# Edge sums as jobs of a packed 128-edge tile and 128 nodes, on one Trainium2 core

### What is the reference?

```python
# layer one (x: 6250x256, edge_attr: 100000x256)
h = relu(layernorm(x))
agg = zeros_like(h).at[src].add(edge_attr)
h = concatenate([h, agg, attention(h, u) @ Wo.T + bo], axis=1)
x = x + relu(h @ W1.T + b1) @ W2.T + b2
# layer two
h = relu(layernorm(x))
ht = relu(h @ lW1 + lb1)
msg = sigmoid(exp(wp) * ht[src] + bp)
s = clip(segment_sum(msg, dst), 1e-6, 0.9999999)
c = (log(s / (1 - s)) - bp) / exp(wp)
bundle = concatenate([ht, c], axis=1) @ Wn + bn
x = x + h + relu(bundle / norm(bundle))
```

### What was edited?

Edges are cut into five groups of 20,000; the first goes by scatter, and there are nine sorted groups where there were seven. Sorted edges fill 157 tiles without padding. The work of TensorE is a list of 205 jobs per group (157 tiles and 48 tails), each a tile and a block of 128 nodes; the tile's place in a ring of 64 comes from a register, and so does VectorE's target in `agg`. The one-hot is now the stationary operand (128x128), the rows the moving one; `agg` is node-major. The columns of the sort are handled four at a time in five two-input VectorE operations whose innermost dimension is a pair; ScalarE has no part in them. The ring takes the space of `pre`, so `pre` goes to DRAM and back, and so does `ht`; the sums of layer two are transposed on TensorE in the last stage.

```diff
+SW = 128
+NWS = -(-N // SW)
-GROUPS = 4
+GROUPS = 5
 SPREAD = 1
...
-TILES = (EG + (P - 1) * NW) // P
+TILES = -(-EG // P)
+TAILS = NWS - 1
+JT = TILES + TAILS
+NLOC = 160
+RING = 64
 SLOTS, TB = 5, 4
...
+OHS = 12
+BATCH = 4
+BATCHES = COLS // BATCH
+COLUMN_OPS = 5
+LAG = 5
+LAST_STEP = 146
...
-        pre = sb("pre", [P, NW * CH])
-        ring = sb("ring", [P, BODY * D])
+        store = sb("store", [P, (NW + 2 * CHB) * CH])
...
+        def spread_over(budgets):
+            total = list(itertools.accumulate(budgets))
+            cuts = [0] + [sum(w <= WORK[-1] * c / total[-1] + 1e-6 for w in WORK) - 1 for c in total]
+            return [range(a, b) for a, b in zip(cuts, cuts[1:])]
+
+        HEADED = spread_over([0.95 if t < TAILS else 1.37 for t in range(LAST_STEP)])
+        PLAIN = spread_over([1.0] * LAST_STEP)
+        BLOCKS = spread_over([1.0] * EBLKS)
...
+        def steps(stage):
+            for g in STAGES[stage]:
+                for t in range(TILES):
+                    yield g, t
+            for t in range(TAILS):
+                yield STAGES[stage][-1] + 1, t
+
+        def jobs_at(stage, g, t):
+            jobs = []
+            if t < TAILS and g - 1 in STAGES[stage]:
+                jobs.append((g - 1, TILES + t))
+            if g in STAGES[stage]:
+                jobs.append((g, t))
+            return jobs
+
+        ORDER = [job for stage in range(2) for g, t in steps(stage) for job in jobs_at(stage, g, t)]
+        NTH = {job: n for n, job in enumerate(ORDER)}
+        JOBS1 = G1 * JT
...
+            def pre_store(n):
+                sp.wait_ge(s_pv, 2 + n + 1)
+                sp.dma_start(pre_dram[n], pre[:, n * CH:(n + 1) * CH]).then_inc(s_ps, 16)
...
+                sp.dma_start(ht_dram[bass.ds(n, 1)].rearrange("o p f -> (o p) f"), pre[:, bass.ds(n * CH, CH)]).then_inc(s_hs, 16)
+                    sp.dma_start(slot2k(ring, CHB + q), ht_dram[bass.ds(n, 1)].rearrange("o p f -> (o p) f")).then_inc(s_xl[q], 16)
...
+            def gathers(table_dram, g):
+                gp.wait_ge(s_dec, g + 1)
+                stage = 0 if g < G1 else 1
+                for t in range(TILES):
+                    at, done = g * TILES + t, 0
+                    old_g, old_t = divmod(at - RING, TILES)
+                    if at >= RING and old_g in STAGES[stage]:
+                        done = NTH[old_g, old_t + TAILS] + 1
+                    old = beat_of(g, t) - SLOTS
+                    if t % TB == 0 and old // BEATS in STAGES[stage]:
+                        done = max(done, NTH[old // BEATS, old % BEATS * TB] + 1)
+                    if done:
+                        gp.wait_ge(s_mm, done)
+                    gp.indirect_dma_start(out=store[:, at % RING * D:(at % RING + 1) * D], out_offset=None, in_=table_dram,
+                                          in_offset=bass.IndirectOffsetOnAxis(ap=idx_all[:, table(g, t, TILES)], axis=0)
+                                          ).then_inc(s_g[beat_of(g, t) % SLOTS], 16)
...
-            def column(sig, u):
...
-                ins = dve.scalar_tensor_tensor(out=ohr[K, s, :].rearrange("p (v r) -> p v r", v=2),
...
-                    ins = ts(mov[K, DPLACE[s], :], iota16[K, 0:TILES], c, None, ALU.is_equal)
+            def column_atom(sig, n):
+                batch, op = divmod(n, COLUMN_OPS)
+                at = sig * BATCHES + batch
+                b = at % 2
+
+                def pairs(tab, c0):
+                    t = tab[K, c0 + batch * BATCH:c0 + (batch + 1) * BATCH].rearrange("p (a i) -> p a i", i=2)
+                    return lambda width: t.unsqueeze(2).to_broadcast([KP, BATCH // 2, width, 2])
+
+                def grid(t, width):
+                    return t.rearrange("p (a n i) -> p a n i", a=BATCH // 2, i=2)
+
+                def numbers(width):
+                    return iota2[K, 0:width, :].unsqueeze(1).to_broadcast([KP, BATCH // 2, width, 2])
+
+                if op == 0:
+                    if at >= 2:
+                        dve.wait_ge(s_colmm, at - 1)
+                    dve.tensor_tensor(grid(tmov[K, b, :], TILES), numbers(TILES), pairs(ttab, 0)(TILES), ALU.is_equal)
+                elif op == 1:
+                    if at:
+                        dve.wait_ge(s_col, at)
+                    dve.tensor_tensor(grid(hits[K, :], P), numbers(P), pairs(rtab, 0)(P), ALU.is_equal).then_inc(s_hit, 1)
+                elif op == 2:
+                    dve.tensor_tensor(grid(jmov[K, b, :], JT), numbers(JT), pairs(jtab, 0)(JT), ALU.is_equal)
+                else:
+                    v = op - 3
+                    dve.wait_ge(s_hit, at + 1)
+                    r = dve.tensor_tensor(grid(ohr[K, b, v, :], P), grid(hits[K, :], P), pairs((v1, v2)[v], sig * COLS)(P), ALU.mult)
+                    if v:
+                        r.then_inc(s_col, 1)
...
+            def add_job(g, p):
+                n = NTH[g, p]
+                off = dve.value_load(off_all[0:1, table(g, p, JT)], min_val=0, max_val=(NWS - 1) * D)
+                to = agg[:, bass.ds(off, D)]
+                dve.wait_ge(s_mm, n + 1)
+                if n:
+                    dve.wait_ge(s_acc, n)
+                dve.tensor_tensor(to, pt[n % TB][:, 0:D], to, ALU.add).then_inc(s_acc, 1)
...
+            def tiles(stage):
+                for g, t in steps(stage):
+                    if t == 0 and g in STAGES[stage]:
+                        dve.wait_ge(s_off, g + 1)
+                    jobs, atoms = jobs_at(stage, g, t), atoms_at(stage, g, t)
+                    half = len(atoms) // 2 if len(jobs) == 2 else len(atoms)
+                    for a in atoms[:half]:
+                        sort_atom(g + 1, a)
+                    add_job(*jobs[0])
+                    for a in atoms[half:]:
+                        sort_atom(g + 1, a)
+                    if len(jobs) == 2:
+                        add_job(*jobs[1])
...
+            def columns(sig, batch):
+                at = sig * BATCHES + batch
+                b = at % 2
+                pe.wait_ge(s_col, at + 1)
+
+                def column(t, a, i):
+                    return t.rearrange("p (a n i) -> p a n i", a=BATCH // 2, i=2)[:, a, :, i]
+
+                for a in range(BATCH // 2):
+                    for i in range(2):
+                        mm(pS[:, 0:TILES], column(ohr[K, b, 0, :], a, i), column(tmov[K, b, :], a, i), False, False, True)
+                        r = mm(pS[:, NLOC:NLOC + JT], column(ohr[K, b, 1, :], a, i), column(jmov[K, b, :], a, i), False, False, True)
...
-            def tiles(group):
-                for tau in range(group * TILES, (group + 1) * TILES):
-                    b, j = tau // TB % SLOTS, tau % TB
-                    if j == 0:
-                        pe.wait_ge(s_g[b], (tau // BODY + 1) * (16 * TB))
-                    pe.wait_ge(s_oh, tau + 2)
-                    pe.wait_ge(s_acc, tau + 1)
-                    for m in range(KD):
-                        r = mm(pt[j][:, m * WIN:(m + 1) * WIN], ring_rows[:, b, j, m * P:(m + 1) * P], ohv[:, tau % OHR, :], True, True)
-                    r.then_inc(s_mm, 1)
-                    k = tile_job(tau)
-                    if k is not None:
-                        sort_job(k)
+            def sum_job(g, p):
+                n = NTH[g, p]
+                slot = pe.value_load(slot_all[0:1, table(g, p, JT)], min_val=0, max_val=(RING - 1) * D)
+                pe.wait_ge(s_oh, n + 1)
+                if n >= TB:
+                    pe.wait_ge(s_acc, n - TB + 1)
+                mm(pt[n % TB][:, 0:D], ohv[:, n % OHS, :], store[:, bass.ds(slot, D)], True, True).then_inc(s_mm, 1)
...
+            def sums_transpose(n):
+                if n >= 2:
+                    pe.wait_ge(s_v4, n - 1 + (n % CHB == 0))
+                for j in range(2):
+                    for k in range(KD):
+                        r = pe.transpose((pA, pB)[n % CHB % 2][:, k * WIN + j * P:k * WIN + (j + 1) * P],
+                                         agg[:, n * CH + j * D + k * P:n * CH + j * D + (k + 1) * P], ident[:, :])
+                r.then_inc(s_ft, 1)
```

More of the change, by code:

```diff
@@ L46 @@
 COLS = EG // KP
-TILES = (EG + (P - 1) * NW) // P
-SLOTS, TB = 5, 4
[L49 to L68, removed]
+TILES = -(-EG // P)
+TAILS = NWS - 1
+JT = TILES + TAILS
+NLOC = 160
+BOTH = NLOC + JT
+RING = 64
+SLOTS, TB = 5, 4
+BEATS = -(-TILES // TB)
+OHS = 12
+QUAD = 4
+SEGS = 7
+WSEG = NWS // SEGS
+SLOTW = 2
+BATCH = 4
+BATCHES = COLS // BATCH
+COLUMN_OPS = 5
+SCAN_ATOM = SEGS
+COUNT_ATOM = 2 * SEGS
+PLACE_ATOM = COUNT_ATOM + 2
+SLOT_ATOM = PLACE_ATOM + 9
+TREE_ATOM = SLOT_ATOM + -(-NWS // SLOTW)
+SPLIT_ATOM = TREE_ATOM + 8
+RANK_ATOMS = SPLIT_ATOM + 4
+FINAL_ATOM = RANK_ATOMS + BATCHES * COLUMN_OPS + 5
+ATOMS = FINAL_ATOM + 6
+LAG = 5
+LAST_STEP = 146
 CHB = 5
 CBODIES = NW // CHB
-VBIAS = 2048
-LOW = 4096
 EPS = 1e-5
 FMAX = 3.4028234663852886e38
[L75 to L78, removed]
+EB = 4
 EB = 4
@@ L159, in gnn_program @@
```

(144 more changed lines are left out.)

466 lines of the change are left out of this document (197 added, 269 removed).

### Where does the old version spend its time?

One profiled execution on the slowest core, in us unless ns is written; L12 is line 12 of the kernel. 1 busy time (PEld: TensorE's weight loads), 2 busy tenths in 40 slices (PEclk: granted clock), 3 DMA queues, 4 the chain that ended last, 5 costly groups with the idle time before them and its releaser, 6 DMA issues.

```text
span 3081.1 us, 48439 instructions
## 1 busy us (share of the span) xinstructions
PE 2359.3 (77%) x11631; PEld 1825.1 (59%) x11631; DVE 2368.9 (77%) x5518; ACT 1833.2 (59%) x4827; POOL 2044.2 (66%) x1876
## 2 busy tenths in 40 slices
PE   1469982888888888885767789888889887777653
PEld 1347761666666666664556566666667666565542
DVE  2776672999899989995654799899989996554555
ACT  0145552777677767771125777677759786665234
POOL 0588777777777777775642677777777777777000
PEclk9678995999999999998988899999999999999787
DMA  8888774333533343336844333533363336335212
GB/s 335 246 171 150 149 133 67 93 102 102 102 93 102 105 99 92 103 103 177 267 161 159 106 97 103 93 104 97 102 103 103 105 104 106 106 106 97 49 37 90
DMA packets 190961, 371.14 MB, mean 120 GB/s; under 512 B 33973, under 2 KB 119510, under 8 KB 188144
## 3 DMA queue, kind: packets, MB, share of 16 engines
q0 software_dynamic: 102144, 227.65, 33.2%
q1 hardware_dynamic: 56960, 85.94, 8.7%
q10 hardware_dynamic: 31600, 54.66, 5.0%
HBM read 290.16 MB, written 77.97 MB: 119 GB/s over the span
## 4 chain that ended last, share of the span: by engine, by line
PE 42%; DMA 26%; POOL 11%; issue 10%; DVE 4%; ACT 3%; another core or an unknown queue 1%; DVEq 1%; ACTq 1%; SPq 0%; POOLq 0%
PE bank L1265 40%; DMA ring<-g_table,idx_all 12%; DMA ring<-in_edge_attr,idx_all 9%; POOL ring L536 7%; DMA agg_copy<-agg 3%; POOL agg_copy L523 2%; DVE agg L1041 1%; DVEq L1034 1%; DMA msk<-agg_copy 1%; ACTq L717 1%; DMA cum<-agg_copy 1%; ACT ring L609 1%; ACT pre L627 1%; PE bank L1384 1%
## 5 line engine op out<-in xcount | busy, mean ns | idle before, releaser
L1265 PE MATMUL bank<-oh,ring 128*128 128x256 f32 x6160 | 1632.1, 396 | 318.5 <-DMA ring<-g_table,idx_all 156.4
L1265 PEld LDWEIGHTS bank<-oh,ring 128*128 128x128 f32 x6160 | 1098.4, 195 | 506.5 <-DMA ring<-g_table,idx_all 205.7
L1041 DVE TENSOR_TENSOR agg<-bank,agg 128x512 f32 x1540 | 1056.3, 686 | 264.2 <-PE bank L1265 236.7
L536 POOL DMA_INDIRECT ring<-g_table,idx_all x880 | 874.8, 994 | 278.5 <-issue 178.5
L536 POOL DMA_INDIRECT ring<-in_edge_attr,idx_all x660 | 678.2, 1028 | 200.9 <-issue 127.2
L702 ACT ACTIVATE oh<-dist 128x256 f32<-128x256 f32 x1540 | 579.7, 403 | 236.9 <-PE bank L1265 233.3
L983 DVE SCALAR_TENSOR_TENSOR ohr<-iota,sc 125x256 f16<-125x256 f16 x1400 | 665.6, 478 | 53.4 <-POOL agg L528 45.0
L694 ACT ACTIVATE dist<-iota,nloc_all 128x256 f32<-128x256 f32 x1540 | 657.1, 497 | 13.5 <-PE bank L1529 0.7
L649 ACT ACTIVATE smov<-iota,sc 125x220 f16<-125x220 f16 x560 | 255.7, 469 | 317.4 <-PE bank L1265 259.0
L523 POOL DMA_INDIRECT agg_copy<-agg x196 | 316.6, 1615 | 188.6 <-ACT agg L636 95.5
L1265 PE MATMUL bank<-mov,ohr 125*128 125x220 f16 x1680 | 297.8, 261 | 34.2 <-DVE mov L790 33.9
(11 more groups left out here) (205 smaller groups left out, 1764.5 us busy)
## 6 DMA issues: line engine op xcount, KB each, us to landing
agg_copy<-pre ACTq DMA_DIRECT2D x4, 6400.0 KB, 30.0
agg<-in_edge_attr SPq DMA_DIRECT2D x48, 512.0 KB, 4.3
ring<-in_x SPq DMA_DIRECT2D x72, 256.0 KB, 4.9
ring<-g_table,idx_all POOLq DMA_INDIRECT x880
msk<-agg_copy ACTq DMA_DIRECT2D x52, 256.0 KB, 4.0
cum<-agg_copy ACTq DMA_DIRECT2D x48, 256.0 KB, 4.3
ring<-in_edge_attr,idx_all POOLq DMA_INDIRECT x660
x_scratch<-ring SPq DMA_DIRECT2D x25, 256.0 KB, 3.6
```

Source lines behind the costliest of these rows:

```text
L536: gp.indirect_dma_start(out=ring_rows[:, b, j, :], out_offset=None, in_=table, in_offset=bass.IndirectOffsetOnAxis(ap=idx_all[:, table_at( ...
L1041: dve.tensor_tensor(to, pt[tau % TB][:, :], to, ALU.add).then_inc(s_acc, 1)
L1265: return pe.matmul(o, l, r, start=start, stop=stop, skip_group_check=skip)
```

### How long did it take before?

| what | value |
|---|---|
| time, median of 3 | 3081.34 us |
| profiled execution, its time / its span | 3082.89 us / 3081.1 us |
| PE (TensorE) busy | 2359.3 us, 77% |
| DVE (VectorE) busy | 2368.9 us, 77% |
| ACT (ScalarE) busy | 1833.2 us, 59% |
| POOL (GpSimd) busy | 2044.2 us, 66% |
| granted TensorE clock, mean | 0.923 |

### Did it help?

The edit cost 3.9% of the run time.

The changed kernel takes 3201.97 us, the median of 9 runs (3190.88 to 3209.25), against 3081.07 us before in the same runs: 1.0392 times as long, 95% interval 1.0373 to 1.041. It became slower by 3.9%.

What follows compares the result with a forecast made beforehand. VectorE was taken to bound the sorted groups. Edge stage +54 us, second stage -63, early scatter -74 and round trips with transposes some +20 gave about -63; leaning on overlap of short operations, it forecast 3,005 us, range 2,850 to 3,200.

Steps and rivals of the forecast that it cites:

- The sum: Sorted group: additions 86 us, sort batches 102, ranking 58, less a tenth for overlap, giving 221 us of VectorE time.
- A sorted group would take 221 us: Groups sorted beside their sums: VectorE's instruction time less a tenth is 221 us, above the gathers' 198 us.
- 0.15 us per operation of a batch: Sort: fixed cost of each of five operations in 40 batches, besides 0.6 ns per element; 102 us per group together.
- VectorE, busy 273.70 of 290 us, sets the pace already before: Sorted groups of the kernel before: VectorE leads; it still sets the pace after, at 221 us against 198 us.
- An unsorted group would go at the gathers' pace, 198 us: Group without a sort beside it, in the second stage: 157 gathers of 1.26 us set its time, 198 us.
- The tail jobs would cost 25 us per stage: End of the edge stage and of the second stage: the tail jobs add 25 us to each.
- Halved matmul passes are off the path: TensorE in the groups: passes fall from 880 to 410 per group, but off the path, so no gain was counted.
- The stages before were taken as 855 and 1,170 us: Edge stage and second stage of the kernel before: 855 and 1,170 us, the bases for changes of +54 and -63.
- the forecasts of 909 and 1,107 us: Edge stage: 4 x 221 + 25 = 909 us; second stage: 4 x 221 + 198 + 25 = 1,107 us.
- The round trips of `pre` and `ht` and the transposes cost some 20 us: Sending pre and ht to DRAM and back and transposing the sums adds some 20 us.
- The early scatter would lose 74 us, 36 issues of 2.08 us: Scatter at the start: 36 fewer issues of 2.08 us each take 74 us off.
- The strongest way to slower: paired broadcasts at 1.04 ns per element: Sort operations on VectorE: 47 us more per group, kernel near 3,380 us; no chance of its own, slower overall 0.33.

### Why was the prediction wrong?

The prediction was 3,005 us, faster, with 2,850 to 3,200 us as the range. Measured were 3201.97 us. The main cause of the slower kernel is the register load that goes with each of the 1,845 jobs, on VectorE for the target and on TensorE for the tile: with both replaced by constants the kernel took 3029.42 us, 173 us less, and 1.6% less than the kernel before. The sum had put this load at nothing.

- *A sorted group would take 221 us, the sum of VectorE's instructions less a tenth that overlaps.* This step failed. The instructions were sized well, rather too high: 205 additions of 426 ns are 87 us (86 forecast), 40 batches of the sort of 492 + 431 + 592 + 2 x 431 ns are 95 us (102 forecast), and the rest of a group, the ranking above all, is about 57 us (58 forecast). The forecast's 0.15 us per operation of a batch stands in no row of before; the operations of 512 and 820 elements of the changed kernel give 0.16 us. But the sum held only instructions, and no register load. The load is 0.30 us and 0.19 us of register work, which in the last group start 25 ns after the addition ahead of them, and the next addition waits for them. An addition of 0.42 us does not cover that. With two or more operations of the sort between two additions 38 ns are idle on the mean (700 to 1300 us); with none 379 ns, and the additions start 0.82 us apart. The changed kernel has 207 such pairs among 530 additions, the kernel before 12 among 451. Over all additions 179 ns are idle before one, 68 ns before the change. In the kernel before the load cost nothing; without it that kernel took 3080.14 us against 3078.5. Whether the longer addition or the sort work between additions kept it free there, no run parts. Measured was 232.5 us a group; without VectorE's load 218.0, without both loads 214.0. The sum was right, within 7 us, for a kernel without the loads.
- *VectorE, busy 273.70 of 290 us, sets the pace already before.* The chain of waits of the kernel before (followed back, at each step, to what released it; 600 to 1300 us) goes to TensorE's passes, the gathers' landings and their issue for 84%, and to VectorE for about 6%: VectorE was nearly full, but waited for tiles. The changed kernel has fewer gathers and half the passes per group; in its chain VectorE with its loads has about 55%, and the gathers have nothing.
- *An unsorted group would go at the gathers' pace, 198 us.* It took 210.5 us, and 195.3 without both loads: the load is the missing term here too.
- *The tail jobs would cost 25 us per stage.* From the last gather on they took 56.1 and 49.6 us, the last 48 additions alone 41 and 42. Here neither sort nor gather covers anything: an addition starts every 0.82 us, a job of TensorE every 0.86 to 0.89 us. Without both loads the tails took about 30 us, the last 48 additions 25 to 26; without VectorE's load alone still 53.1 and 49.4, without TensorE's alone 55.5 and 47.2. Either load by itself holds the tails up.
- *Halved matmul passes are off the path.* The chain of waits of the kernel before does not bear this out: 39.7% of it are TensorE's passes. What halving them was worth, no run shows. With TensorE's load alone removed the kernel took 3192.63 us, 9 us less and within the spread of the changed kernel's runs; VectorE's load then held the jobs at nearly the same pace. With VectorE's alone removed it took 3111.49.
- *The stages before were taken as 855 and 1,170 us.* From the first gather to the last addition they take 892.0 and 1159.9 us, so the forecasts of 909 and 1,107 us stood for +17 and -53 us and not for +54 and -63. Read so, the same sum would have come out some 27 us lower still.
- *The round trips of `pre` and `ht` and the transposes cost some 20 us.* This term was mis-sized: the middle stage, where the copies are folded in, grew by 62.6 us and the last by 18.2. In the loop that folds the copies in, ScalarE's queue put the copy back and four DMA issues ahead of a relu that the next product needs; with the relu first the loop fell from 225.3 to 195.0 us (164.7 before the change) and the kernel to 3181.5. The load of `pre` itself was 8 us; the 22 us that remain stay open. The 18 us of the last stage were not tried.
- *The early scatter would lose 74 us, 36 issues of 2.08 us.* The first gather came 55 us earlier. GpSimd's busy time in the scatter fell by 316.6 - 260.4 = 56.2 us; its idle time was 188.6 and is 189.5 us. The idle part of the 2.08 us did not shrink with the count.
- *The strongest way to slower: paired broadcasts at 1.04 ns per element.* It did not happen: (592 - 431) ns over 820 - 512 elements is 0.52 ns, half of that. The Trainium skill (VectorE: DVE Perf Modes, What auto-detection actually checks) allows two elements per cycle if every tensor is 16-bit with step 1, and the trace agrees, operands whose innermost dimension is a broadcast pair included.

### What carries over to other kernels?

When work is cut into more and shorter jobs addressed through registers, count the register load of each job on each engine as a term of its own, and hold it against the instruction that it runs behind: half the instruction can cost nearly as much time as the whole one (an addition of 0.42 us every 0.82 us here, one of 0.69 us every 0.89 us before). Look for places where two such jobs follow each other with nothing between; putting other work there, or loading several targets ahead, was not tried here. Two engines that each load a register per job can hide each other's cost: removing one alone gave 9 or 90 us, removing both 173. So remove both, and take the same load out of the old kernel as a control. A releaser named in a wait row is the last event and need not be the cause: the idle time stayed the same here when the named engine was relieved of its load.

### What did the runs show of the hardware?

A register load took 0.30 us (median) on VectorE and on TensorE, with 0.19 and 0.15 us of register work behind it. What it cost differed: 173 us for the 1,845 jobs with both loads in the changed kernel, nothing measurable for VectorE's 1,540 loads in the kernel before.

The granted clock of TensorE was lower after the change. A sorted stretch of the changed kernel, and of the same without VectorE's load (the clock is the third number from the end):
```profile
core 0: us, PE busy (x) PEld busy (x) DVE busy (x) ACT busy (x) POOL busy (x), PEclk, DMA share, GB/s
920.00:1150.00 230.00, 184.06 (x725) 93.66 (x725) 196.22 (x535) 117.51 (x413) 163.27 (x157) 0.91 0.31 90
```
```profile
920.00:1150.00 230.00, 187.47 (x766) 91.53 (x766) 208.64 (x598) 124.33 (x435) 174.97 (x167) 0.99 0.33 96
```
In two sorted stretches TensorE has 0.91 to 0.93 after and 0.97 to 0.99 with VectorE's load gone; it has 0.97 in a sorted message group of the kernel before. A mean below 1.00 lies between the two levels, 1.2 and 2.4 GHz. With both loads gone it is 0.93 and 0.96 in these stretches, and the groups are shorter still, so the clock alone does not set the pace; how much of the 90 us came through it was not separated. In the loop that folds the copies in, where neither load stands, the clock was 0.83 after and 0.86 with both loads gone, and the stage was 12.7 us shorter; that is part of the 173 us.
